# The order of GpSimd's helpers and of the routing steps within a batch of a pipelined attention and expert kernel

## The chip, the cores and the metric

The kernel runs on one core of one Trainium2 chip. The metric is the device time of one execution in microseconds (us). Engines are named as in the profile: PE is TensorE, PEld its weight load, DVE VectorE, ACT ScalarE, POOL GpSimd, SP SyncE, which only issues DMAs here.

## The reference

`x` is 8 x 512 x 256, the context 8 x 512 x 192. Cut to what is computed:

```python
x = x + tanh(g_xattn) * cross_attention(layernorm(x), ctx)       # 4 heads of 64, softmax over 512 keys
def ffn(z):                                                       # z = layernorm(x)
    gates = top2(softmax(ln(z) @ router_w.T + router_b))          # 2 of 8 experts, weights renormalised
    ys = [gelu(ln_e(z) @ W1[e].T + B1[e]) @ W2[e].T + B2[e] for e in range(8)]
    return sum_e(gates[:, e] * ys[e])
x = x + tanh(g_ffn) * ffn(x)
```

## The kernel before, in words

The program has two parts. The first handles attention and routing, one **batch** of 512 tokens at a time, 8 batches (b = 0 to 7). The second runs the experts on tiles of 256 tokens, sorted by expert through DRAM. The change touches only the first.

Float32 products are made of three float16 products: a value is split into a high part (ACT rounds it) and a low part (DVE or POOL subtracts). A "low part" below is that subtraction.

A batch is 16 **units**, u = 0 to 15, one for each block of 128 queries and each head. In a unit PE transposes the probabilities of unit u (`turn`, L1139), computes the scores of unit u + 2 (`scores`), and weighs the values with the probabilities of unit u - 1 (`weigh`, L1148). ACT takes the exponential and the high part of the turned probabilities; DVE takes the row maximum (L1661) and their low part (L1531). PE, ACT and DVE each run their list in program order.

Between these, each unit can carry **side steps**, placed by the table `UNIT_OF` (L270): the projections for batch b + 1 (`xT0/1` transposes of normalised x, `k0/1`, `q0/1`, `v0/1`) and the finish of batch b - 1 (`oT0/1` transposes of the attention output, `out0/1` its projection with the residual, `zT0/1` transposes of the normalised result, `logits` of the router, `prefix` the counts that give every token its row in its expert's region). `oT0` of unit 1 is PE's first side step of a batch, and it waits for the last normalisation of the attention output by DVE (L1671, in unit 0). Other tables place the rest: `AT` (L275) the statistics, normalisations and gates, `ROUTE` (L283) the twelve short routing steps of DVE (`routing`, L1423: logits to top two and their one-hot codes). `route(u, k)` runs a list of them at one of four gaps of a unit, between DVE's larger instructions. `NEEDS` (L284) makes `q0` wait for the low part of `xT1`, and `logits` for that of `zT1`.

POOL has one list for a batch, in `batch` at L749. Its parts are:
- `ctx_low` (L695): low part of the context of b + 1, wanted by `k0`.
- `residual` (L700): adds the output bias to the residual rows `x2`, wanted by `out0` on DVE (L1472).
- `w1_scale` (L722) and `w1_low` (L717): two pieces of the first expert weight.
- `scale_of_z` (L709 to L712) and `scale_of_x` (L688 to L691): the scale of a layer norm from statistics that DVE has made. `scale_of_x(b + 2)` waits for `ln_stats`, and this is raised after DVE's last `bn_aggr` (L1359) of the same batch. `AT["x_stats"]` puts that in unit 9:

```python
def scale_of_x(b):
    pool.wait_ge(ln_stats, b + 1)
```

- `turned_low` (L741): low part of `xT0/1` and of `zT0/1`, after ACT has copied the bank (L851).
- `scatter` (L733): 8 indirect DMAs that send the rows of a batch to their experts' regions. It works on batch b - 2.

The waits of PE on this are in two lines:

```python
if step.needs:
    from_turned, count = step.needs
    pe.wait_ge(turned_lo if from_turned else side_done, count)
```

The last batch (b = 7) has other lists and makes no projections.

Of the kernel before, what the change touches and what calls it, by code (L numbers as in the profile page):

```python
# [38 lines left out]
def build(nc, x, ctxT, g_xattn, g_ffn, WqT, WkT, WvT, WoT, bo, rls, rlb, rwT, rb, els, elb, w1T, b1, w2T, b2, out):  # L39
    B, S, D = x.shape  # L40
# [33 lines left out]
    with ExitStack() as stack:  # L74
# [30 lines left out]
        def qk():  # L105
# [137 lines left out]
        z_stats = sem("z_stats")  # L243
# [24 lines left out]
        PRE = ["xT0", "xT1", "k0", "k1", "q0", "q1", "v0", "v1"]  # L268
        POST = ["oT0", "oT1", "out0", "out1", "zT0", "zT1", "logits", "prefix"]
        UNIT_OF = {"oT0": 1, "oT1": 1.5, "xT0": 2, "out0": 2.5, "xT1": 3, "out1": 3.5, "k0": 5, "k1": 6, "q0": 7, "q1": 8,  # L270
                   "zT0": 9.5, "zT1": 10, "v0": 11, "logits": 12, "v1": 13, "prefix": 14}

        BOTH = list(UNIT_OF)

        AT = {"ctx_high": 0, "z_norm": (7, 7, 8, 8), "gap": 14, "w1_high": (4, 5), "x_stats": (6, 7, 8, 9), "x_norm": (13, 14, 14, 15),  # L275
              "z_stats": (3, 3, 4, 4), "o_norm": (5, 9, 13), "w1_first": (5, 6, 11, 12)}
        LAST_W2_HIGH = {0: (2,), 2: (3,), 3: (4,), 4: (5,), 5: (6,), 6: (7,), 9: (8,), 10: (9,), 11: (10,), 14: (11, 12)}
        LAST_W2_LOW = {1: (2,), 3: (3,), 4: (4,), 5: (5,), 6: (6,), 7: (7,), 10: (8,), 11: (9,), 12: (10,), 14: (11,)}
        FIRST_W2 = {7: 0, 9: 1}
        X_AHEAD = 2  # L280


        ROUTE = {(12, 3): (0, 1, 2, 3), (13, 0): (4, 5, 6, 7), (13, 1): (8, 9, 10, 11)}  # L283
        NEEDS = {"q0": "xT1", "logits": "zT1", "out0": "oT1"}  # L284


        TURNED = ("xT", "zT")
# [3 lines left out]
        class Step:  # L291
# [1 line left out]

            def __init__(self, name, turned, bank, n, k, hi, bank_before, needs):
                self.taken = int(UNIT_OF[name])
                self.name, self.unit, self.bank, self.n, self.k, self.hi = name, UNIT_OF[name], bank, n, k, hi
# [4 lines left out]
        def numbered(names, n0, turned0, own0, hi0, kinds=TURNED, banks=2):  # L303


            steps, turned, own, hi, at = [], turned0, own0, hi0, {}
            for i, name in enumerate(names):
                is_turned = name.rstrip("01") in kinds
                before = steps[i - banks] if i >= banks else None
                bank_before = (side_done, own0 - 1 + i)  # L310
                if before:
                    bank_before = (side_done, before.k + 1) if not before.turned else (turned_lo, before.k + 1) if n0 == 0 else (turned_copied, before.k - 1)
                elif n0 == 0:
                    bank_before = (side_done, 0)
                at[name] = (is_turned, (turned if is_turned else own) + 1)
                steps.append(Step(name, is_turned, i % banks, n0 + i, turned if is_turned else own, hi, bank_before, at.get(NEEDS.get(name))))
# [10 lines left out]
        def steps_of(b):  # L327


            if isinstance(b, int) and b == 0:  # L330
                return numbered(PRE, 8, 2, 6, 6)
            names = POST if isinstance(b, int) and b == B - 1 else BOTH
            return numbered(names, b * 16, b * 4, b * 12, b * 8 + 4)

        def wait(eng, s, n):

# [80 lines left out]
        def w1_pieces(b):  # L417

            return range(4) if b == 0 else range(2 * b + 2, min(2 * b + 4, PIECES))
# [235 lines left out]
        def _(pool):  # L655
# [91 lines left out]
            scale_of_x(1)  # L747

            def batch(b, par):  # L749
                final = b == B - 1  # L750
                if not final:
                    ctx_low(b + 1)
                    if b == 0:
                        pool.wait_ge(gates_done, 1)
                        residual(0)
                    if b > 1:
                        residual(b - 1)
                else:
                    residual(b - 1)
                    scatter(b - 2, (0,))  # L760
                for n in w1_pieces(b)[:2]:
                    w1_scale(n, n % 2)
                if b > 0:
                    scale_of_z(b - 1)
                for step in steps_of(b):
                    if step.kind == "xT":
                        turned_low(step)
                if final:
                    scatter(b - 2, (1,))
                for n in w1_pieces(b)[:2]:  # L770
# [11 lines left out]
                for n in w1_pieces(b)[2:]:  # L782
# [49 lines left out]
        def _(act):  # L832
# [83 lines left out]
            def batch(b, par):  # L916
                first, final = isinstance(b, int) and b == 0, isinstance(b, int) and b == B - 1
                for u in range(UNITS):
# [31 lines left out]
                    if u == AT["gap"] and not first:  # L950
                        gap(b - 1)

            def gap(b):
# [383 lines left out]
        def _(v):  # L1337
# [177 lines left out]
            def batch(b, par):  # L1515
                first, final = isinstance(b, int) and b == 0, isinstance(b, int) and b == B - 1

                def route(u, gap_in_unit):

                    if not first:  # L1520
                        for n in ROUTE.get((u, gap_in_unit), ()):
                            routing(b - 1, n)

                for u in range(UNITS):
# [8 lines left out]
                    if u in AT["o_norm"]:  # L1533
                        normalise(b, AT["o_norm"].index(u), par)
# [339 lines left out]
```

## Time and profile before

| | |
|---|---|
| median of 3 runs | 759.29 us (759.21 to 760.83) |
| the profiled execution's own time | 760.34 us |
| its span, first to last instruction | 758.6 us |
| PE, PEld busy | 93%, 78% |
| DVE, ACT, POOL busy | 78%, 60%, 47% |
| batches b = 1 to 6 | from 68.96 to 303 us, some 39 us each |
| mean granted TensorE clock | 0.992 of 2.4 GHz |

A row of a timeline reads: start in us from the span's start, duration in us, engine, line of the source, operation, output <- inputs, count; in square brackets how long the engine was idle before it and which instruction ended that idle time. Successive instructions of one engine overlap in their records by a fraction of a tenth of a us.

### The profile page before, as it was taken

How to read it: one execution, taken by the hardware profiler on the slowest of the kernel's cores; microseconds unless marked ns; L12 is line 12 of the kernel's file. 1: busy time of each engine (PE TensorE's matmuls, PEld its weight loads, DVE VectorE, ACT ScalarE, POOL GpSimd, SP SyncE). 2: the span in 40 equal slices, each digit the busy share in tenths (PEclk: the TensorE clock that was granted, in tenths of full speed). 3: DMA queues.
4: the chain of work that ended last, by engine and by line, in shares of the span. 5: the costliest groups of instructions: out<-in, count | busy, mean ns of one | idle time of the engine just before them, and what ended most of it. 6: DMA issues, size and time to landing. Idle time of an engine off the chain costs nothing.

```text
span 758.6 us, 22693 instructions
## 1 busy us (share of the span) xinstructions
PE 705.3 (93%) x7282; PEld 593.1 (78%) x7283; DVE 590.3 (78%) x1423; ACT 451.9 (60%) x913; POOL 359.1 (47%) x297
## 2 busy tenths in 40 slices
PE   8778989898989899979999999999899999999994
PEld 6646676766666667878889989888889888889884
DVE  5788898989898988987678787777677767777763
ACT  3769888888888888877655533433434323333421
POOL 3487546777778686545226413322223053322333
PEclk9999999999999999989999999999999999999998
DMA  8754443636372727775235523345333843323313
GB/s 216 218 117 129 130 117 97 205 89 212 86 216 65 210 71 210 216 237 162 44 50 171 97 41 58 49 105 154 100 44 52 257 60 52 50 48 42 56 18 39
DMA packets 69300, 86.98 MB, mean 115 GB/s; under 512 B 7776, under 2 KB 62304, under 8 KB 69024
## 3 DMA queue, kind: packets, MB, share of 16 engines
q1 hardware_dynamic: 55696, 67.63, 31.8%
q0 software_dynamic: 13520, 18.23, 14.5%
q8 instruction: 52, 0.85, 0.5%
q14 instruction: 32, 0.26, 0.1%
HBM read 44.25 MB, written 29.00 MB: 97 GB/s over the span
## 4 chain that ended last, share of the span: by engine, by line
PE 51%; DVE 16%; ACT 9%; issue 9%; POOL 7%; DMA 5%; DVEq 1%; SPq 0%; ACTq 0%; POOLq 0%
PE psum L1059 46%; DVE neg_max L1661 3%; DVE arena L1531 2%; POOL arena L741 2%; ACT arena L910 2%; DMA rows_r<-expert_rows 2%; ACT arena L928 2%; PE psum L1082 2%; PE psum L1195 1%; PE psum L1145 1%; POOL expert_rows L733 1%; DMA acc_rows<-v_y,y_idx 1%; DVE arena L1565 1%; DMA out<-v_y,y_idx 1%; DVEq L387 1%
## 5 line engine op out<-in xcount | busy, mean ns | idle before, releaser
L986 ACT ACTIVATE late<-psum,b_s 128x256 f32<-128x256 f32 (+1 forms) x320 | 125.1, 451 | 140.3 <-PE psum L1059 140.2
L1059 PE MATMUL psum<-arena,late 128*128 x1728 | 194.6, 273 | 0.7 <-issue 0.4
L1059 PE MATMUL psum<-v_z,w_hi 128*128 128x256 f16 (+1 forms) x1248 | 186.3, 262 | 4.3 <-DVE v_z L1695 4.0
L1059 PEld LDWEIGHTS psum<-arena,late 128*128 128x128 f16 x1728 | 168.8, 98 | 20.6 <-issue 1.4
L1059 PE MATMUL psum<-v_z,w_lo 128*128 128x256 f16 x496 | 135.2, 273 | 0.0
L804 POOL DMA_INDIRECT acc_rows<-v_y,y_idx x40 | 65.1, 1627 | 148.1 <-DVE v_y L1742 124.1
L1059 PEld LDWEIGHTS psum<-v_z,w_hi 128*128 x1248 | 116.1, 98 | 17.7 <-issue 6.2
L1716 DVE TENSOR_TENSOR late<-late 128x512 f16<-128x512 f32 x144 | 98.8, 693 | 8.3 <-ACT late L999 4.5
L804 POOL DMA_INDIRECT out<-v_y,y_idx x30 | 47.5, 1585 | 111.4 <-DVE v_y L1742 67.3
L910 ACT ACTIVATE arena<-psum,neg_max 128x512 f32<-128x512 f32 x128 | 88.5, 692 | 12.4 <-DVE neg_max L1661 12.4
L1661 DVE TENSOR_REDUCE neg_max<-psum 128x1 f32<-128x512 f32 x128 | 87.0, 681 | 3.9 <-PE psum L1059 2.9
L1531 DVE TENSOR_TENSOR arena<-psum,arena 128x512 f16<-128x512 f32 x112 | 76.6, 684 | 15.1 <-ACT arena L928 14.7
L1145 PE MATMUL psum<-ident,arena 128*128 128x128 f32 x512 | 80.7, 280 | 6.3 <-ACT arena L910 6.1
L928 ACT ACTIVATE arena<-psum 128x512 f16<-128x512 f32 (+1 forms) x128 | 77.3, 604 | 6.0 <-PE psum L1145 5.8
L1059 PE MATMUL psum<-arena 128*128 128x512 f16 x256 | 76.0, 379 | 0.8 <-DMA arena<-arena 0.8
L914 ACT ACTIVATE v_z<-v_z 128x512 f16<-128x512 f32 x35 | 22.0, 629 | 83.3 <-DVE v_z L1686 83.3
L1714 DVE CAST late<-late 128x512 f16<-128x512 f32 x108 | 46.4, 430 | 24.6 <-ACT late L986 20.3
L1145 PEld LDWEIGHTS psum<-ident,arena 128*128 128x128 f32 x512 | 55.2, 141 | 9.8 <-ACT arena L910 6.9
L1059 PEld LDWEIGHTS psum<-v_z,w_lo 128*128 x496 | 48.5, 98 | 5.7
L1686 DVE TENSOR_SCALAR v_z<-psum,els_s,elb_s 128x256 f32<-128x256 f32 (+1 forms) x80 | 37.3, 512 | 18.7 <-issue 17.1
L1059 PEld LDWEIGHTS psum<-v_y,arena 128*128 128x128 f16 (+1 forms) x704 | 40.8, 118 | 12.7 <-DVE arena L1531 6.6
L722 POOL TENSOR_SCALAR stage<-stage 128x1024 f32<-128x1024 f32 x16 | 44.7, 2802 | 4.2 <-DMA stage<-in_w1T 3.6
(242 smaller groups left out, 1179.8 us busy)
## 6 DMA issues: line engine op xcount, KB each, us to landing
arena<-arena SPq DMA_DIRECT2D x92, 128.0 KB, 2.4
rows_r<-expert_rows SPq DMA_DIRECT2D x32, 260.0 KB
stage<-in_w1T SPq DMA_DIRECT2D x16, 512.0 KB, 6.1
arena<-in_x SPq DMA_DIRECT2D x8, 512.0 KB, 4.2
late<-in_x SPq DMA_DIRECT2D x8, 512.0 KB, 4.9
late<-in_w2T SPq DMA_DIRECT2D x8, 512.0 KB, 5.5
acc_rows<-late SPq DMA_DIRECT2D x8, 512.0 KB, 3.2
stage<-in_w2T SPq DMA_DIRECT2D x8, 512.0 KB, 6.3
```

Of the source, the lines that this page charges most:

```text
L722: pool.tensor_scalar(stage[s][:, :], stage[s][:, :], W_SCALE, None, ALU.mult).then_inc(stage_scaled, 1)
L804: pool.indirect_dma_start(to, bass.IndirectOffsetOnAxis(ap=y_idx[par][:, s:s + 1], axis=0), y_out[par][:, s, :], None, compute_op=ALU.add) ...
L910: act.activation(prob[t], bank_s[t], ACT.Exp, bias=neg_max[:, t:t + 1]).then_inc(exp_done, 1)
L928: act.activation(pT[t] if final else pT_hi[t], bank_t[t], ACT.Copy).then_inc(pT_hi_done, 1)
L986: last = act.activation(hid[:, m, cols], bank_h[m][:, cols], ACT.Gelu, bias=b1_s[:, bass.ds(e * HC + 2 * m + i, 1)], scale=1.0 / W_SCALE)
L1059: last = pe.matmul(dst, a, b_, start=start and i == 0, stop=stop and i == len(pairs) - 1)
L1145: last = pe.transpose(bank_t[t][:, k * P:(k + 1) * P], prob[t][:, k * P:(k + 1) * P], ident[:, :])
L1531: v.tensor_tensor(pT_lo[t], bank_t[t], pT_hi[t], ALU.subtract).then_inc(pT_lo_done, 1)
L1661: v.tensor_reduce(neg_max[:, t:t + 1], bank_s[t], AX.X, ALU.max, negate=True).then_inc(max_done, 1)
L1686: last = v.tensor_scalar(z_aff[:, c, s * wide:(s + 1) * wide], bank[:, c * TILE + s * wide:c * TILE + (s + 1) * wide], els_s[:, col], elb_ ...
L1714: v.tensor_copy(h_hi[h][:, cols], hid[:, m, :]).then_inc(h_hi_done, 1)
L1716: v.tensor_tensor(h_lo[h][:, cols], hid[:, m, :], h_hi[h][:, cols], ALU.subtract).then_inc(h_lo_done, 1)
```

## The change

It changes the order within a batch, and nothing in what is computed.

- POOL, batches 0 to 6: `residual` comes ahead of `ctx_low` (b > 1) and has a new wait, for the slots of batch b - 2 (`rows_ready`). The two low parts of x are taken one behind each of the two scalings of w1; before, they came behind both and behind `scale_of_z`. `scale_of_x` and the first four of the eight sends of batch b - 2 come ahead of the low parts of z, the other four stay behind them. Before, the low parts of z came first, then `scale_of_x`, then all eight sends.
- DVE, ACT and PE, batches 1 to 6: the routing steps, which stood in units 12 and 13, are spread over units 12 to 14; `prefix` and the gates (`gap`) go from unit 14 to 15; the normalisation of the third block (`o_norm`) goes from unit 13 to 14.
- The last batch keeps its tables under names of their own (`LAST_ROUTE`, `LAST_O_NORM`, `LAST_GAP`, `LAST_UNIT`). There, `residual` gets the new wait too.

```diff
-                   "zT0": 9.5, "zT1": 10, "v0": 11, "logits": 12, "v1": 13, "prefix": 14}
+                   "zT0": 9.5, "zT1": 10, "v0": 11, "logits": 12, "v1": 13, "prefix": 15}
...
-        AT = {"ctx_high": 0, "z_norm": (7, 7, 8, 8), "gap": 14, "w1_high": (4, 5), "x_stats": (6, 7, 8, 9), "x_norm": (13, 14, 14, 15),
-              "z_stats": (3, 3, 4, 4), "o_norm": (5, 9, 13), "w1_first": (5, 6, 11, 12)}
+        AT = {"ctx_high": 0, "z_norm": (7, 7, 8, 8), "gap": 15, "w1_high": (4, 5), "x_stats": (6, 7, 8, 9), "x_norm": (13, 14, 14, 15),
+              "z_stats": (3, 3, 4, 4), "o_norm": (5, 9, 14), "w1_first": (5, 6, 11, 12)}
+        LAST_O_NORM, LAST_GAP = (5, 9, 13), 14
...
-        ROUTE = {(12, 3): (0, 1, 2, 3), (13, 0): (4, 5, 6, 7), (13, 1): (8, 9, 10, 11)}
+        ROUTE = {(12, 3): (0, 1, 2, 3), (13, 0): (4, 5), (13, 1): (6, 7), (14, 0): (8, 9), (14, 1): (10, 11)}
...
             def batch(b, par):
-                final = b == B - 1
-                if not final:
+                final, pieces = b == B - 1, w1_pieces(b)
+                if b > 1:
+                    pool.wait_ge(rows_ready, b - 1)
+                    residual(b - 1)
+                if final:
+                    scatter(b - 2, (0,))
+                else:
                     ctx_low(b + 1)
...
-                    if b > 1:
-                        residual(b - 1)
-                else:
-                    residual(b - 1)
-                    scatter(b - 2, (0,))
-                for n in w1_pieces(b)[:2]:
-                    w1_scale(n, n % 2)
+                xT, zT = ([step for step in steps_of(b) if step.kind == kind] for kind in ("xT", "zT"))
+                for n in range(2):
+                    if not final:
+                        w1_scale(pieces[n], n)
+                        turned_low(xT[n])
                 if b > 0:
                     scale_of_z(b - 1)
-                for step in steps_of(b):
-                    if step.kind == "xT":
-                        turned_low(step)
...
-                for step in steps_of(b):
-                    if step.kind == "zT":
-                        turned_low(step)
                 if b + X_AHEAD < B:
                     scale_of_x(b + X_AHEAD)
-                for n in w1_pieces(b)[2:]:
+                if b > 1 and not final:
+                    scatter(b - 2, (0,))
+                for step in zT:
+                    turned_low(step)
+                for n in pieces[2:]:
                     w1_low(n, n % 2)
                 if b > 1 and not final:
-                    scatter(b - 2)
+                    scatter(b - 2, (1,))
```

How the instructions stand, at the two places that the prediction speaks of. In these rows `arena<-rows_r` is a low part of x, `late<-rows_r` one of z, `w_lo` a low part of w1, `DMA expert_rows` a send. After the change the lines are numbered 3 or 4 higher.

POOL, from the low parts of z of batch 2 to those of batch 3, before:

```order
L741 TENSOR_TENSOR late<-rows_r,late 128x512 [waits turned_copied,turned_hi] x2
L688 TENSOR_TENSOR rs<-mv,minus 128x4 [waits ln_stats,ln_done]
...
L733 DMA expert_rows<-rows_b,slot_i 35072x260 [waits rows_sent,rows_ready,gates_written]
L733 DMA expert_rows<-rows_b,slot_i 35072x260 x7
L695 TENSOR_TENSOR arena<-arena 96x1024 [waits ctx_hi_done]
L700 TENSOR_TENSOR late<-late,tanh_bo 128x1024 [waits xres_loaded]
L722 TENSOR_SCALAR stage<-stage 128x1024 [waits stage_in0]
L722 TENSOR_SCALAR stage<-stage 128x1024 [waits stage_in1]
L709 TENSOR_TENSOR rs<-mv,minus 128x4 [waits z_stats]
...
L741 TENSOR_TENSOR arena<-rows_r,arena 128x512 [waits turned_copied,turned_hi] x2
L717 TENSOR_TENSOR w_lo<-stage,w_hi 128x1024 [waits stage_hi] x2
```

And with the change, from the last sends of batch 2's list to those of batch 3's:

```order
L736 DMA expert_rows<-rows_b,slot_i 35072x260 x4
L703 TENSOR_TENSOR late<-late,tanh_bo 128x1024 [waits xres_loaded,rows_ready]
L698 TENSOR_TENSOR arena<-arena 96x1024 [waits ctx_hi_done]
L725 TENSOR_SCALAR stage<-stage 128x1024 [waits stage_in0]
L744 TENSOR_TENSOR arena<-rows_r,arena 128x512 [waits turned_copied,turned_hi]
L725 TENSOR_SCALAR stage<-stage 128x1024 [waits stage_in1]
L744 TENSOR_TENSOR arena<-rows_r,arena 128x512 [waits turned_copied,turned_hi]
...
L720 TENSOR_TENSOR w_lo<-stage,w_hi 128x1024 [waits stage_hi] x2
L691 TENSOR_TENSOR rs<-mv,minus 128x4 [waits ln_stats,ln_done]
...
L736 DMA expert_rows<-rows_w,slot_i 35072x260 [waits rows_sent,rows_ready,gates_written]
L736 DMA expert_rows<-rows_w,slot_i 35072x260 x3
L744 TENSOR_TENSOR late<-rows_r,late 128x512 [waits turned_copied,turned_hi] x2
L736 DMA expert_rows<-rows_w,slot_i 35072x260 x4
```

The low parts of x now stand ahead of `scale_of_z`, and the wait for `ln_stats` and four sends now stand ahead of the low parts of z.

PE's `prefix` (its first matmul is `hot,before`) stands right behind the first scores of the next batch, in unit 14, before:

```order
L1059 MATMUL psum<-arena 128x512 [waits q_placed,k_placed,exp_done]
L1059 MATMUL psum<-arena 128x512
L1059 MATMUL psum<-hot,before 128x8 [waits gap_done,side_done]
```

With the change a `weigh`, a `turn` and a `scores` (all of the next unit's start) come between these scores and `prefix`.

## Rows read from the trace of the kernel before

**Rows 1.** Who waited for whom on PE: us in total, times, longest us.
```profile
PE psum L1059 <- DVE arena L1531: 11.2, 16, 2.1
PE psum L1059 <- DVE hot L1441: 7.1, 7, 2.5
PE psum L1059 <- POOL arena L741: 4.9, 7, 0.8
PE psum L1082 <- DVE late L1671: 3.7, 7, 0.7
```

**Rows 2.** Timeline of PE, batch 4: `oT0`, `q0`, first and last `logits`, next `scores`, `prefix`, next `oT0`.
```profile
186.09 0.63 PE L1082 MATMUL psum<-ident,late 128*128 128x128 f32 x4 [0.53 <-DVE late L1671]
...
201.51 1.46 PE L1059 MATMUL psum<-arena,wqo 128*128 128x512 f16 x6 [0.75 <-POOL arena L741]
...
213.37 0.17 PE L1059 MATMUL psum<-rw_hi,late 128*128 128x8 f16 x1
...
213.95 0.17 PE L1059 MATMUL psum<-rw_hi,late 128*128 128x8 f16 x1
...
214.81 0.59 PE L1059 MATMUL psum<-arena 128*128 128x512 f16 x2
...
218.78 0.17 PE L1059 MATMUL psum<-hot,before 128*128 128x8 f16 x1 [0.80 <-DVE hot L1441]
...
225.16 0.63 PE L1082 MATMUL psum<-ident,late 128*128 128x128 f32 x4 [0.53 <-DVE late L1671]
```

**Rows 3.** Timeline of DVE, batch 4: last `bn_aggr` of x, logits, the next row maximum.
```profile
210.02 0.38 DVE L1359 BATCH_NORM_AGGREGATE mv<-stats 128x2 f32<-128x6 f32 x4 [0.16 <-DVE stats L1354]
...
214.78 0.18 DVE L1398 SCALAR_TENSOR_TENSOR logit<-psum,rbias 128x32 f32<-128x32 f32 x1
...
215.76 0.68 DVE L1661 TENSOR_REDUCE neg_max<-psum 128x1 f32<-128x512 f32 x1
```

**Rows 4.** Timeline of POOL, batch 4: low parts of x, of w1, of z, `scale_of_x`, sends.
```profile
199.09 2.27 POOL L741 TENSOR_TENSOR arena<-rows_r,arena 128x512 f16<-128x512 f32 x2
201.32 4.23 POOL L717 TENSOR_TENSOR w_lo<-stage,w_hi 128x1024 f16<-128x1024 f32 x2
209.38 1.16 POOL L741 TENSOR_TENSOR late<-rows_r,late 128x512 f16<-128x512 f32 x1 [3.83 <-ACT rows_r L851]
211.42 1.15 POOL L741 TENSOR_TENSOR late<-rows_r,late 128x512 f16<-128x512 f32 x1 [0.88 <-ACT rows_r L851]
212.53 0.20 POOL L688 TENSOR_TENSOR rs<-mv,minus 128x4 f32<-128x4 f32 x1
...
214.44 0.20 POOL L691 TENSOR_TENSOR rs<-rs 128x4 f32<-128x4 f32 x1 [0.18 <-POOL rs L690]
215.62 1.11 POOL L733 DMA_INDIRECT expert_rows<-rows_b,slot_i  x1 [0.98 <-issue]
...
219.58 0.96 POOL L733 DMA_INDIRECT expert_rows<-rows_b,slot_i  x1 [0.30 <-issue]
```

**Rows 5.** Who waited for whom, all engines: `scale_of_x` on DVE's statistics.
```profile
POOL rs L688 <- DVE mv L1359: 14.0, 2, 11.4
```

**Rows 6.** Timeline of PE, last batch: its longest wait between batch 1 and the experts.
```profile
335.41 0.17 PE L1059 MATMUL psum<-hot,before 128*128 128x8 f16 x1 [2.53 <-DVE hot L1441]
```

**Rows 7.** Busy us by stretch and engine; PEclk is the granted clock.
```profile
334.00:336.00 2.00, 0.59 (x16) 0.62 (x17) 1.79 (x10) 2.00 (x4) 0.00 (x0) 1.00 1.09 368
336.00:338.00 2.00, 2.00 (x19) 2.00 (x18) 1.81 (x6) 1.50 (x5) 0.00 (x0) 0.87 0.52 166
...
342.00:344.00 2.00, 1.68 (x8) 1.70 (x9) 2.00 (x4) 0.93 (x2) 1.84 (x1) 0.50 0.43 94
344.00:346.00 2.00, 2.00 (x19) 1.71 (x17) 1.96 (x5) 1.75 (x4) 1.39 (x3) 0.92 0.55 189
...
752.00:754.00 2.00, 0.00 (x0) 0.00 (x0) 0.00 (x0) 0.00 (x0) 0.95 (x1) 0.97 0.66 71
```

**Rows 8.** The same view, batch 4 as a whole.
```profile
186.00:225.00 39.00, 35.45 (x422) 26.64 (x422) 34.70 (x86) 33.59 (x64) 29.48 (x27) 1.00 0.53 147
```

More of the change, by code:

```diff
@@ L280, in build @@
         X_AHEAD = 2
-        ROUTE = {(12, 3): (0, 1, 2, 3), (13, 0): (4, 5, 6, 7), (13, 1): (8, 9, 10, 11)}
+        ROUTE = {(12, 3): (0, 1, 2, 3), (13, 0): (4, 5), (13, 1): (6, 7), (14, 0): (8, 9), (14, 1): (10, 11)}
+        LAST_ROUTE = {(12, 3): (0, 1, 2, 3), (13, 0): (4, 5, 6, 7), (13, 1): (8, 9, 10, 11)}
+        LAST_UNIT = {"prefix": 14}
         NEEDS = {"q0": "xT1", "logits": "zT1", "out0": "oT1"}
@@ L291, in build, with __init__ @@
         class Step:
-            def __init__(self, name, turned, bank, n, k, hi, bank_before, needs):
-                self.taken = int(UNIT_OF[name])
-                self.name, self.unit, self.bank, self.n, self.k, self.hi = name, UNIT_OF[name], bank, n, k, hi
+            def __init__(self, name, turned, bank, n, k, hi, bank_before, needs, units):
+                self.taken = int(units[name])
+                self.name, self.unit, self.bank, self.n, self.k, self.hi = name, units[name], bank, n, k, hi
                 self.turned = turned
@@ L301, in __init__, with numbered @@
                 self.bank_before, self.needs = bank_before, needs
-        def numbered(names, n0, turned0, own0, hi0, kinds=TURNED, banks=2):
+        def numbered(names, n0, turned0, own0, hi0, kinds=TURNED, banks=2, units=UNIT_OF):
             steps, turned, own, hi, at = [], turned0, own0, hi0, {}
@@ L315, in numbered @@
                 at[name] = (is_turned, (turned if is_turned else own) + 1)
-                steps.append(Step(name, is_turned, i % banks, n0 + i, turned if is_turned else own, hi, bank_before, at.get(NEEDS.get(name))))
+                steps.append(Step(name, is_turned, i % banks, n0 + i, turned if is_turned else own, hi, bank_before, at.get(NEEDS.get(name)), units))
                 turned += is_turned
@@ L332, in steps_of @@
             names = POST if isinstance(b, int) and b == B - 1 else BOTH
-            return numbered(names, b * 16, b * 4, b * 12, b * 8 + 4)
+            return numbered(names, b * 16, b * 4, b * 12, b * 8 + 4, units={**UNIT_OF, **LAST_UNIT} if b == B - 1 else UNIT_OF)
         def wait(eng, s, n):
@@ L755, in batch @@
                         residual(0)
-                    if b > 1:
-                        residual(b - 1)
-                else:
-                    residual(b - 1)
-                    scatter(b - 2, (0,))
-                for n in w1_pieces(b)[:2]:
-                    w1_scale(n, n % 2)
+                xT, zT = ([step for step in steps_of(b) if step.kind == kind] for kind in ("xT", "zT"))
[3 more added lines that the diff above has]
+                        turned_low(xT[n])
                 if b > 0:
                     scale_of_z(b - 1)
-                for step in steps_of(b):
-                    if step.kind == "xT":
-                        turned_low(step)
                 if final:
                     scatter(b - 2, (1,))
-                for n in w1_pieces(b)[:2]:
+                for n in pieces[:2]:
                     w1_low(n, n % 2)
@@ L774, in batch @@
                     pool.memset(v_last[:, :, :, HD:HDS], 1.0).then_inc(values_one, 1)
-                for n in w1_pieces(b)[2:]:
+                for n in pieces[2:]:
                     w1_scale(n, n % 2)
-                for step in steps_of(b):
-                    if step.kind == "zT":
-                        turned_low(step)
                 if b + X_AHEAD < B:
                     scale_of_x(b + X_AHEAD)
-                for n in w1_pieces(b)[2:]:
+                if b > 1 and not final:
+                    scatter(b - 2, (0,))
+                for step in zT:
+                    turned_low(step)
+                for n in pieces[2:]:
                     w1_low(n, n % 2)
                 if b > 1 and not final:
-                    scatter(b - 2)
+                    scatter(b - 2, (1,))
             over_batches(pool, batch)
@@ L949, in batch @@
                             w2_high(n)
-                    if u == AT["gap"] and not first:
+                    if u == (LAST_GAP if final else AT["gap"]) and not first:
                         gap(b - 1)
@@ L1520, in route @@
                     if not first:
-                        for n in ROUTE.get((u, gap_in_unit), ()):
+                        for n in (LAST_ROUTE if final else ROUTE).get((u, gap_in_unit), ()):
                             routing(b - 1, n)
@@ L1532, in batch @@
                     route(u, 1)
-                    if u in AT["o_norm"]:
-                        normalise(b, AT["o_norm"].index(u), par)
+                    if u in (LAST_O_NORM if final else AT["o_norm"]):
+                        normalise(b, (LAST_O_NORM if final else AT["o_norm"]).index(u), par)
                     elif u == 0 and not first:
```

## The prediction

> **What bounds the kernel now.** I read the busy shares first, then PE's waits, then one batch on each engine, batch 4, since batches 2 to 5 repeat one another within a few hundredths of a us. The attention part is bound by nothing that is idle much: in 39.00 us of batch 4 PE is busy 35.45, DVE 34.70, ACT 33.59, POOL 29.48 [rows 8]. PE's waits tell where it is not its own master [rows 1]: 4.9 us for POOL's low part of x (seven waits, one a batch from 0 to 6), 7.1 us in `prefix` for DVE's last routing step, 11.2 us for the low parts of the turned probabilities, 3.7 us at `oT0`. The timeline of batch 4 shows their order [rows 2]: 0.75 us at `q0` in unit 7, then 0.80 at `prefix`, then 0.53 at `oT0`. The reader is to see two halves. From `oT0` to about unit 9 PE sets the pace, so a wait removed there is time gained. From the logits to the next `oT0` DVE sets it: it takes the logits at 214.78, though the last matmul of them ended at 213.95 + 0.17 = 214.12 [rows 2, 3]. All three of PE's later waits are on DVE, so moving one of them only moves the wait.
>
> I count in each batch from `oT0` on PE. Before, in batch 4 (start 186.09): `q0` at 15.42, `bn_aggr` done at 210.40, that is 24.31, `logits` at 27.28, the next `oT0` at 39.07 [rows 2, 3].
>
> **The change part by part.**
>
> *Low parts of x earlier.* Before, they end at 199.09 + 2.27 = 201.36 and `q0` starts at once behind them [rows 2, 4]. They stand behind both scalings and `scale_of_z`; between the scalings they would be done some 5 us earlier, since four tiny instructions that wait for DVE are no longer ahead. This removes 0.75 us in each of batches 1 to 6 and about 0.4 in batch 0 (the rest of the 4.9 [rows 1]). All that follows in the PE half moves up by 0.75, the statistics of x included: `bn_aggr` is done at 24.31 - 0.75 = 23.56, PE is at the logits at 27.28 - 0.75 = 26.53.
>
> *Residual first.* It only ends a DVE wait under `out0`, at a place where PE does not wait for DVE: nothing. Its new wait, for slots made in unit 15, ends before the batch's first out-projection is due. If it came late it would cost DVE, not PE, at first. I take 0, with -1 to +1 us over the kernel.
>
> *Routing in units 12 to 14, prefix in 15, third normalisation in 14.* The same DVE instructions stand in another order within the DVE half. PE's 0.80 us at `prefix` turns into longer waits at the low parts or at `oT0`, which only DVE's sum decides. Nothing by itself; at most 7.1 - 2.5 = 4.6 us over six batches if these waits were all real (the longest, 2.5 us, is in the last batch, which keeps its order) [rows 1, 6].
>
> *`scale_of_x` and four sends ahead of the low parts of z.* This is the part that decides. Before, the low parts of z ran as soon as ACT had copied the bank, and the second ended at 211.42 + 1.15 = 212.57, only 0.8 us before the logits that need it [rows 2, 4]. `scale_of_x` ran behind them, at 212.53, by when DVE's statistics had been done for 2 us [rows 3, 4]. Now it stands ahead, and it cannot start before `bn_aggr` of unit 9. That it does wait where it comes early is seen elsewhere in this trace, 11.4 us in one case [rows 5]. So, in batches 2 to 5:
> - `bn_aggr` done at 23.56, POOL starts 0.2 later, 23.75 (estimated from the small gaps between two engines in these rows);
> - `scale_of_x` takes 212.53 to 214.64, that is 2.11: 25.86;
> - four sends with the gap ahead of them, 214.64 to 219.58 + 0.96 = 220.54: 5.90, done at 31.76 [rows 4];
> - two low parts of z back to back, 2.27 as the pair of x takes: 34.03;
> - PE starts 0.15 later (201.36 to 201.51 at `q0`): logits at 34.2 and not 26.53. **A PE wait of 7.6 us, four times.**
>
> Who is behind it: on PE's list the `weigh`, `turn` and `scores` of the next units, so ACT and DVE run dry within a unit. From there the DVE half has to be run in full: 39.07 - 27.28 = 11.79 before. DVE starts it fresh, but its next row maximum has to wait for scores that PE makes behind the logits: they end at 214.81 + 0.59 = 215.40, 2.03 after the logits' start, where DVE came to it at 215.76, 2.39 after it [rows 2, 3]. So only some 0.3 is won: 11.5. The next `oT0` is at 34.2 + 11.5 = 45.7, **+6.6 us a batch**.
>
> *The clock.* The granted clock is 1.00, so 2.4 GHz, in the whole of batch 4 [rows 8]. The one place where it falls before the end is in the last batch, after PE waited 2.53 us: it falls to 0.50 (1.2 GHz) near 337.5 (a mean of 0.87 over 336 to 338 is 1.48 us at 1.00 and the rest at 0.50) and is back near 344.3 (0.92 over 344 to 346), 6.8 us in all, although PE is busy nearly throughout [rows 6, 7]. Once PE has run out of work it falls again, near 753.9 [rows 7]. A wait of 7.6 us is three times the one at 335, so I expect a fall in each of the four waits. Part of the low stretch lies in the wait, where it costs nothing. I take 5 us of it behind the wait, at half speed: 2.5 us of PE work lost, and with PE at half speed PE, not DVE, sets the pace there, so nearly all of it counts. Bounds: 0 if the clock holds, 5 if it stays low for 10 us. The Trainium skill (TensorE: Matmul & The Clock Gate, section "HAM oscillation — how this bites in real kernels") tells of a kernel whose PE waits at every tile and starts each tile at the lower clock. By that rule the fall comes in each of the four batches; without it the sum would be 10 us less. The trace agrees as far as it goes, with its one fall and its 6.8 us.
>
> *The other batches.* Batch 1 has `scale_of_x` ahead of the low parts but no sends: 25.86 + 2.27 + 0.15 = 28.3 against 27.28 before, less the 0.3: +0.7. Batch 6 has four sends but no `scale_of_x`: two low parts of w1 take 4.23, and they and the sends (5.9) start from about 13 and end near 23, about when ACT's copy is there; no wait, and the 0.75 of `q0` is gained. Batch 0: -0.4. The last batch: 0.
>
> **Sum.** 4 x (6.6 + 2.5) + 0.7 - 0.75 - 0.4 = 36.4 - 0.45 = +35.95. On the profiled execution's own 760.34 us that is 796.3; that execution stood 1.05 above the median, so I give **795**.
>
> **The rivals.**
>
> 1. *The same stall at full clock.* 4 x 6.6 - 0.45 = +26, so 785. For it: most of the low stretch may fall into the wait. Against: 337.5 to 344.3, with PE busy.
>
> 2. *Faster: POOL gets to the low parts of z in time.* One mechanism: the gap of 3.83 + 0.88 us in which POOL waits for ACT's copy [rows 4] takes up four sends, and `q0` no longer waits. Then 4.9 us are gained [rows 1], 755 to 754. It decides if the low parts of z are done by 26.5. Against it, the sends alone take 5.9 and the gap is 4.7; above all `scale_of_x` is ahead, which alone puts the start of the first send past 26. It would need statistics that are there before unit 9, or sends of under 0.2 us.
>
> 3. *The clock stays low for long.* If it stood at 0.50 for 20 us behind each wait, the DVE half and the first units of the next batch would run at half PE speed: 10 us a batch lost and not 2.5, so 825. The Trainium skill (same page, section "🔬 Part 4: PE-mode transpose") says that transposes do not count as PE activity for the clock; this kernel has four in each unit, so by this rule the clock might come back late. Against: it holds 1.00 over a whole batch full of transposes, and came back after 6.8 us in the last one [rows 7, 8].
>
> 4. *No change.* It would take a gain in routing that pays for the stall; no row offers the 26 us or more.
>
> **How the numbers follow.** Stall with a lower clock: 0.72. Stall at full clock: 0.17. Long low clock: 0.06. Faster: 0.04. Within 0.2% (about 1.5 us, and about what a measurement of this kernel can tell from no change): 0.01. The range takes in the stall at full clock less 0.5 us a batch for my hand-kept chain (785 - 2 = 783), and on the other side 5 us of loss a batch (795 + 10 = 805). That leaves out the long low clock and the gain. Slower: 0.72 + 0.17 + 0.06 = 0.95.
>
> **What the changed profile would show.** PE's wait at the first matmul of `logits`, put down to POOL's low part, 7 to 8 us in batches 2 to 5, 1 to 2 us in batch 1, none in batch 6. The wait at `q0` gone. A wait of POOL's `scale_of_x` on `bn_aggr` in batches 1 to 5, about 6 us each. PE's wait at `prefix` gone, with the waits on DVE's low parts of about the same sum. Batches 2 to 5 some 48 us long, batches 1 and 6 near 39. The granted clock at 0.50 for some us behind each of the four waits. I am wrong if batches 2 to 5 stay under 40 us, or if PE waits at the logits but for less than 5 us; if the waits are 7 to 8 us and the batches are shorter than 46 us, then the clock was my error.

## The result and the profile after

The changed kernel takes 795.93 us (median of 4 runs, 794.06 to 797.95) against 759.25 us for the kernel before on the same chip, a ratio of 1.048 (95% interval 1.045 to 1.051). The profiled execution took 797.95 us, its span is 796.2 us against 758.6.

Who waited for whom on PE, the kernel after (us in total, times, longest us), which answers to [rows 1]:

```profile
PE psum L1063 <- POOL late L744: 30.7, 5, 7.5
PE psum L1063 <- DVE hot L1445: 7.2, 7, 2.6
PE psum L1086 <- DVE late L1675: 5.9, 7, 1.0
...
PE psum L1063 <- DVE arena L1535: 4.0, 3, 1.8
```

The first line is new: PE waits for the low part of z. The wait for the low part of x is gone. The wait at `prefix` (`hot`) has kept its size, those at the low parts of the probabilities have shrunk from 11.2 to 4.0 us, and that at `oT0` has grown.

Timeline of PE, the kernel after: `logits` of batches 1 and 2, then batch 4 from its `oT0` to the next, which answers to [rows 2], then `oT0` of batch 6, a wait in batch 6, and `oT0` of the last batch:

```profile
98.42 0.17 PE L1063 MATMUL psum<-rw_hi,late 128*128 128x8 f16 x1 [1.53 <-POOL late L744]
...
143.58 0.17 PE L1063 MATMUL psum<-rw_hi,late 128*128 128x8 f16 x1 [7.32 <-POOL late L744]
...
205.06 0.63 PE L1086 MATMUL psum<-ident,late 128*128 128x128 f32 x4 [0.97 <-DVE late L1675]
...
239.10 0.17 PE L1063 MATMUL psum<-rw_hi,late 128*128 128x8 f16 x1 [7.51 <-POOL late L744]
...
248.50 0.17 PE L1063 MATMUL psum<-hot,before 128*128 128x8 f16 x1 [0.78 <-DVE hot L1445]
...
252.96 0.63 PE L1086 MATMUL psum<-ident,late 128*128 128x128 f32 x4 [0.89 <-DVE late L1675]
...
300.62 0.63 PE L1086 MATMUL psum<-ident,late 128*128 128x128 f32 x4 [0.98 <-DVE late L1675]
...
332.46 0.59 PE L1063 MATMUL psum<-arena 128*128 128x512 f16 x2 [1.28 <-DMA arena<-arena]
...
339.02 0.63 PE L1086 MATMUL psum<-ident,late 128*128 128x128 f32 x4 [0.69 <-DVE late L1675]
```

Batch 4 is 252.96 - 205.06 = 47.90 us long and was 39.07. Its logits start at 34.04 us of the batch and started at 27.28.

`q0` starts at 14.51 us of the batch and started at 15.42. It and the scores ahead of it, before and after:

```profile
200.16 0.59 PE L1059 MATMUL psum<-arena 128*128 128x512 f16 x2
```

```profile
219.14 0.59 PE L1063 MATMUL psum<-arena 128*128 128x512 f16 x2
219.57 1.46 PE L1063 MATMUL psum<-arena,wqo 128*128 128x512 f16 x6
```

Timeline of POOL, the kernel after, the stretch that answers to [rows 4]: the end of the low parts of w1 (218.05 + 4.23 = 222.28), the wait for the statistics, `scale_of_x`, four sends, the two low parts of z.

```profile
218.05 4.23 POOL L720 TENSOR_TENSOR w_lo<-stage,w_hi 128x1024 f16<-128x1024 f32 x2
228.64 0.20 POOL L691 TENSOR_TENSOR rs<-mv,minus 128x4 f32<-128x4 f32 x1 [6.36 <-DVE mv L1363]
...
231.75 1.11 POOL L736 DMA_INDIRECT expert_rows<-rows_b,slot_i  x1 [0.99 <-issue]
...
235.70 0.96 POOL L736 DMA_INDIRECT expert_rows<-rows_b,slot_i  x1 [0.30 <-issue]
236.69 2.26 POOL L744 TENSOR_TENSOR late<-rows_r,late 128x512 f16<-128x512 f32 x2
```

POOL stands idle for 6.36 us with four sends behind that wait, and the low parts of z end at 238.95, 0.15 before PE starts.

Busy us by stretch, the kernel after, batch 4 (PE, PEld, DVE, ACT, POOL, then the granted clock), which answers to [rows 7]:

```profile
232.00:234.00 2.00, 0.00 (x0) 0.00 (x0) 0.92 (x2) 0.72 (x2) 1.69 (x2) 1.00 1.06 271
234.00:236.00 2.00, 0.00 (x0) 0.00 (x0) 0.00 (x0) 0.00 (x0) 1.39 (x3) 0.76 1.04 350
238.00:240.00 2.00, 0.90 (x30) 0.93 (x31) 0.08 (x1) 0.00 (x0) 1.83 (x2) 0.50 0.05 19
240.00:242.00 2.00, 2.00 (x17) 1.50 (x15) 0.86 (x5) 0.50 (x1) 1.39 (x3) 0.50 0.26 87
244.00:246.00 2.00, 2.00 (x22) 1.65 (x20) 0.74 (x4) 1.08 (x3) 0.00 (x0) 0.68 0.19 67
```

By 235 the clock is at 0.50 (a mean of 0.76 over 234 to 236 is 1.04 us at 1.00), and it is back at about 245.3 (0.68 over 244 to 246), 10.2 us in all, 6.2 of them behind the wait. During the wait ACT and DVE run dry too.

Where the 37.6 us of span come from, by the starts of `oT0` (before 68.96, 108.00, 264.19 and 302.02 for batches 1, 2, 6 and the last; after 70.36, 109.72, 300.62 and 339.02): +1.40 up to batch 1, +0.32 in batch 1, **+34.71 in batches 2 to 5**, +0.57 in batch 6, +0.60 behind. In the last batch PE waits 2.57 us at `prefix` (2.53 before), and the clock is then at 0.50 for 10.2 us, from 371.57, where it was for 6.8.

### The profile page after: what moved, and what is told of

The parts are those of the page before. It is cut to its first block, busy times and chain, and to the rows that moved or that the text cites. A ratio compares the mean times of both kernels' runs of the same rounds, so it can differ in the third digit from the quotient of the medians.

```text
span 796.2 us, 22699 instructions
## 1 busy us (share of the span) xinstructions
PE 721.0 (91%) x7282; PEld 605.7 (76%) x7283; DVE 591.9 (74%) x1423; ACT 451.6 (57%) x913; POOL 360.2 (45%) x297
## 4 chain that ended last, share of the span: by engine, by line
PE 60%; DVE 10%; ACT 8%; issue 7%; DMA 7%; POOL 5%; DVEq 1%; SPq 1%; ACTq 0%; POOLq 0%
PE psum L1063 53%; PE psum L1149 4%; PE psum L1086 2%; POOL expert_rows L736 2%; DMA rows_r<-expert_rows 2%; ACT arena L914 2%; PE psum L1199 2%; DVE neg_max L1665 2%; DMA arena<-arena 1%; POOL late L744 1%; ACT arena L932 1%; DVE arena L1535 1%; DMA acc_rows<-v_y,y_idx 1%; ACT late L885 1%; POOL rs L693 1%
## 5 line engine op out<-in xcount | busy, mean ns | idle before, releaser
L1063 PEld LDWEIGHTS psum<-v_z,w_hi 128*128 x1248 | 116.1, 98 | 17.4 <-issue 6.0
L1149 PE MATMUL psum<-ident,arena 128*128 128x128 f32 x512 | 85.1, 291 | 6.4 <-ACT arena L914 5.5
L1063 PE MATMUL psum<-arena 128*128 128x512 f16 x256 | 79.7, 395 | 1.9 <-DMA arena<-arena 1.9
L1149 PEld LDWEIGHTS psum<-ident,arena 128*128 128x128 f32 x512 | 58.5, 148 | 10.7 <-ACT arena L914 7.3
L1063 PEld LDWEIGHTS psum<-v_y,arena 128*128 128x128 f16 (+1 forms) x704 | 43.1, 122 | 8.3 <-DVE arena L1535 1.3
```

Source lines behind the costliest of these rows:

```text
L1063: last = pe.matmul(dst, a, b_, start=start and i == 0, stop=stop and i == len(pairs) - 1)
L1149: last = pe.transpose(bank_t[t][:, k * P:(k + 1) * P], prob[t][:, k * P:(k + 1) * P], ident[:, :])
```

## The experiments

The ratios are to the kernel before, run on the same chip with them, with their 95% intervals. "A batch" is the distance between two `oT0` on PE in the profiled execution.

**The tail of POOL's list as it was**, all the rest of the change kept:

```diff
-                if b + X_AHEAD < B:
-                    scale_of_x(b + X_AHEAD)
-                if b > 1 and not final:
-                    scatter(b - 2, (0,))
                 for step in zT:
                     turned_low(step)
+                if b + X_AHEAD < B:
+                    scale_of_x(b + X_AHEAD)
+                if b > 1 and not final:
+                    scatter(b - 2, (0,))
```

> The changed kernel with one part undone: the low parts of z again ahead of the norm scale of x and of all sends (which stay in two calls of four). Theory (the stall is made by what stands ahead of the low parts of z): PE's wait at the logits is gone in batches 1 to 5, the clock stays at 1.00 there, and of 36.7 us about 37 to 42 come back, so 754 to 759 us. Rival (the routing spread over three units, prefix in unit 15 and the residual's new wait also cost something): clearly above 760 us.

755.4 us, ratio 0.991 (0.988 to 0.994). Batches 1 to 4 take 37.7 to 37.8 us. Timeline of PE, two successive `oT0` of this kernel:

```profile
182.86 0.63 PE L1086 MATMUL psum<-ident,late 128*128 128x128 f32 x4 [0.82 <-DVE late L1675]
...
216.12 0.17 PE L1063 MATMUL psum<-hot,before 128*128 128x8 f16 x1 [0.72 <-DVE hot L1445]
218.67 0.66 PE L1149 MATMUL psum<-ident,arena 128*128 128x128 f32 x4 [0.27 <-ACT arena L914]
220.58 0.63 PE L1086 MATMUL psum<-ident,late 128*128 128x128 f32 x4 [0.83 <-DVE late L1675]
```

220.58 - 182.86 = 37.72 us. With the logits at 209.22, the way from them to the next `oT0` is 11.36 us. PE does not wait at the logits. So the loss lies wholly in the tail, and the rest of the change is a gain of 1.3 us a batch in batches 1 to 4, more than the 0.75 given for `q0`.

**The tail alone**, on the kernel before:

```diff
+                if b + X_AHEAD < B:
+                    scale_of_x(b + X_AHEAD)
+                if b > 1 and not final:
+                    scatter(b - 2, (0,))
                 for step in steps_of(b):
                     if step.kind == "zT":
                         turned_low(step)
-                if b + X_AHEAD < B:
-                    scale_of_x(b + X_AHEAD)
...
-                    scatter(b - 2)
+                    scatter(b - 2, (1,))
```

> The kernel before with one part of the change alone: norm scale of x and four sends ahead of the low parts of z in GpSimd's list; residual, low parts of x, routing, prefix and gates as before. Theory: the whole loss comes with it, and a little more, since the 0.75 us at q0 stay: PE's wait at the logits 7 to 8 us in batches 2 to 5, about 2 us in batch 1, 796 to 801 us. Rival (the parts only hurt together, for instance through the later rows_ready): under 790 us.

804.0 us, ratio 1.055 (1.052 to 1.058), above what was expected. The four long batches are as expected, 47.8 to 48.0 us with waits of 7.2 to 7.3; the clock is at 0.50 for 6.8 us in each. Two others are longer. Batch 1 takes 41.92 us: behind its wait of 1.52 us the clock falls for 3.4 us, from 98.44. Batch 6 takes 41.14. In it one short instruction of DVE is long. DVE and POOL there:

```profile
333.29 2.59 DVE L1416 TENSOR_TENSOR tmp<-tmp,code 128x32 f32<-128x32 f32 x1
```

```profile
333.47 2.35 POOL L700 TENSOR_TENSOR late<-late,tanh_bo 128x1024 f32<-128x1024 f32 x1
```

It ends when POOL's residual ends. The last two experiments below take that up.

**The norm scale behind, the four sends still ahead:**

```diff
-                if b + X_AHEAD < B:
-                    scale_of_x(b + X_AHEAD)
                 if b > 1 and not final:
                     scatter(b - 2, (0,))
                 for step in zT:
                     turned_low(step)
+                if b + X_AHEAD < B:
+                    scale_of_x(b + X_AHEAD)
```

> The changed kernel with only the norm scale of x put back behind the low parts of z; the four sends stay ahead of them. Theory (the sends fit into the time in which GpSimd waits for ScalarE's copy of z's transposes, and it is the wait for the statistics of unit 9 that pushes them out of it): the sends start near 17.5 us of the batch and end near 23, PE's wait at the logits is under 0.5 us, 754 to 759 us. Rival (the sends, 5.9 us, are the cause by themselves): waits of 5 us and more at the logits, above 780 us.

754.98 us, ratio 0.990 (0.988 to 0.993). Timeline of POOL in a batch whose `oT0` is at 183.07:

```profile
200.47 1.10 POOL L736 DMA_INDIRECT expert_rows<-rows_b,slot_i  x1 [0.17 <-issue]
...
204.40 0.96 POOL L736 DMA_INDIRECT expert_rows<-rows_b,slot_i  x1 [0.30 <-issue]
205.46 1.16 POOL L744 TENSOR_TENSOR late<-rows_r,late 128x512 f16<-128x512 f32 x1
```

The sends run from 17.4 to 22.3 us of the batch and the first low part of z follows at 22.4; PE does not wait at the logits. Half of the sends ahead costs nothing, and gains nothing against the tail as it was: batches 1 to 4 take 37.7 to 37.8 us in both. What hurt was the wait for the statistics in front of them.

**The four sends behind, the norm scale still ahead:**

```diff
                 if b + X_AHEAD < B:
                     scale_of_x(b + X_AHEAD)
-                if b > 1 and not final:
-                    scatter(b - 2, (0,))
                 for step in zT:
                     turned_low(step)
+                if b > 1 and not final:
+                    scatter(b - 2, (0,))
```

> The changed kernel with only the four sends put back behind the low parts of z; the norm scale of x stays ahead of them. Theory: batches 1 to 5 all look like batch 1 of the changed kernel, a wait of 1.5 us at the logits, the clock stays at 1.00, each batch 0.3 to 1 us longer than without it: 757 to 762 us. Rival (the wait for the statistics alone makes most of the loss): above 770 us.

769.2 us, ratio 1.010 (1.006 to 1.013), between the bounds of the theory and those of the rival: the wait is as the theory says, 1.52 to 1.78 us in five batches, but a batch takes 41.0 to 41.3 us, 3.3 more than without it. The stretch behind one of these waits (the logits start at 220.73):

```profile
220.00:222.00 2.00, 1.27 (x37) 1.30 (x38) 0.69 (x4) 0.40 (x1) 1.69 (x2) 0.87 1.07 287
222.00:224.00 2.00, 2.00 (x10) 1.30 (x9) 0.69 (x4) 0.60 (x1) 1.53 (x2) 0.50 1.00 382
224.00:226.00 2.00, 2.00 (x25) 1.65 (x23) 1.78 (x6) 0.24 (x1) 1.39 (x3) 0.77 0.36 127
```

The clock falls here as well, for 3.4 us in each of the five batches. Batch 1 of the changed kernel has the same wait, 1.53 us, with the clock at 1.00 throughout, and takes 39.36 us. So the wait of 1.5 us costs 1.6, and the 3.4 us at half speed 1.7 more. The next kernel bears this out: its batch 1 has the same list as that of the changed kernel and the same wait (1.52 us, the logits at 96.24), but there the clock falls for 3.4 us, and the batch takes 40.86 us:

```profile
98.00:100.00 2.00, 2.00 (x12) 1.33 (x10) 1.76 (x6) 0.48 (x1) 0.00 (x0) 0.53 0.69 270
```

**PE busy in the wait:**

```diff
+                if kind == "logits" and 1 < b + 1 < B - 2:
+                    for _ in range(110):
+                        pe.matmul(dst[:, 0:P], ones[:, :], ones[:, :], start=True, stop=True)
                 if step.needs:
```

> The changed kernel, with 110 matmuls of 128 columns on a constant tile put on TensorE ahead of the wait at the logits in batches 2 to 5 (they write the bank that the logits then overwrite, so no result changes). The wait itself cannot end earlier, only TensorE is busy in it. Theory (the clock makes 2.5 us of each long batch's loss): the granted clock stays at 1.00 in these batches, from the logits to the next oT0 11.3 to 11.6 us instead of 13.9, each batch 45.1 to 45.5 us instead of 47.7, so 9 to 10 us less in all, ratio to the kernel before 1.035 to 1.038. Rival (the restart of the pipeline, not the clock, makes the 2.5 us): no change, 1.048.

785.1 us, ratio 1.032 (1.029 to 1.035), somewhat better than the bounds given. Stretches around one of the waits, the logits at 233.01:

```profile
228.00:230.00 2.00, 2.00 (x39) 2.00 (x37) 0.00 (x0) 0.00 (x0) 1.39 (x3) 1.00 0.99 275
...
232.00:234.00 2.00, 0.99 (x37) 1.00 (x37) 0.19 (x1) 0.00 (x0) 1.83 (x2) 1.00 0.23 77
234.00:236.00 2.00, 2.00 (x22) 1.64 (x19) 1.63 (x7) 0.60 (x1) 1.39 (x3) 1.00 0.23 83
```

The clock holds, DVE and ACT wait as long as before, and the four batches take 44.9 to 45.3 us, each 2.6 to 2.7 less than in the changed kernel. From the logits at 233.01 to the next `oT0` at 244.31 are 11.3 us, about the 11.36 of the kernel without the stall, where the changed kernel has 13.86. That separates the two parts of the loss: the stall, and the lower clock behind it.

**The tables alone**, on the kernel before (the diffs of `UNIT_OF`, `AT` and `ROUTE`, with those of the last batch):

> The kernel before with the tables of the change alone (routing over units 12 to 14, prefix and gates in 15, third normalisation in 14; the last batch as before), GpSimd's list as before. In the kernel with the tail put back a batch takes 37.73 us, 1.31 less than before, and only 0.75 is the wait at q0. Theory A (the DVE half gives the rest): batches of 38.5 to 38.7 us, 2 to 3 us less in all, ratio about 0.996. Theory B (the tables are worth nothing and the rest comes with GpSimd's list): 39.04 us a batch, ratio 1.000.

763.25 us, ratio 1.004 (1.002 to 1.006): slightly slower, against both theories, although batches 1 to 4 take 38.6 to 38.8 us, as theory A says. Batch 6 takes 40.31, and PE waits 3.12 us at the last `oT0`. DVE and POOL of this kernel, ahead of it:

```profile
298.61 2.62 DVE L1460 CAST slot_i<-slot_f 128x8 int32<-128x8 f32 x1
```

```profile
298.84 2.35 POOL L703 TENSOR_TENSOR late<-late,tanh_bo 128x1024 f32<-128x1024 f32 x1
```

A cast of 0.17 us takes 2.62 and ends with POOL's residual. Moving `prefix` to unit 15 has put the two side by side.

**The head of POOL's list alone** (residual first with its wait, low parts of x between the scalings), tables and tail as before:

> The kernel before with the head of GpSimd's list alone (residual first with its new wait, low parts of x between the scalings of w1), tables and tail as before. Theory A of the run with the tables alone says 38.2 to 38.3 us a batch, 5 us less in all, ratio 0.993 to 0.995; theory B says 37.7 us, 8 us less, ratio 0.989 to 0.991.

755.7 us, ratio 0.993 (0.990 to 0.995). Batches 1 to 5 take 38.11 to 38.17 us, within 0.1 us of theory A. The head brings 0.90 to 0.93 us a batch; in batches 1, 2 and 4 this and the 0.4 of the tables make the 1.3 of the two together.

**The changed kernel with the statistics of x earlier:**

```diff
-        AT = {... "x_stats": (6, 7, 8, 9), ...
+        AT = {... "x_stats": (5, 5, 6, 6), ...
```

> The changed kernel with the statistics of x taken in units 5 and 6 instead of 6 to 9, nothing else. Theory (the start of the logits is the sum from the end of the statistics, or from the end of the low parts of w1 if that is later, over norm scale, four sends and two low parts): the norm scale starts near 17.3 us of the batch without a wait, the logits near 27.6 instead of 34.0, with 1 to 1.5 us of wait at the logits, batches of 39 to 41 us (41 if the clock falls), 759 to 772 us. Rival (the sends ahead are enough to block the low parts for long): the wait stays above 4 us.

756.5 us, ratio 0.995 (0.993 to 0.998), better than the bounds given. POOL's norm scale starts at 17.2 us of batch 4 without a wait, and the logits at 27.6. The wait at the logits is 0.80 to 1.11 us in batches 2 to 5 and none in batch 1, these four batches take 38.6 to 39.7 us and the clock does not fall in them. The list of the change is the same; only DVE's date for the statistics has moved.

**The tables alone with a wait** for the slots ahead of the residual in the last batch:

```diff
                 else:
+                    pool.wait_ge(rows_ready, b - 1)
                     residual(b - 1)
```

> The kernel with the tables alone, plus one line: GpSimd waits for rows_ready (the slots of batch 5, a cast of VectorE) before the residual of the last batch. Without it that cast took 2.62 us instead of 0.17, from 298.61, while GpSimd ran the residual from 298.84 to 301.19, and TensorE waited 3.12 us at oT0. Theory (the cast is held up by GpSimd's tensor operation): the cast takes 0.17 to 0.28 us, the wait at oT0 of the last batch is under 1 us, batch 6 takes 37 to 38 us instead of 40.3, and the whole 5 us less than the tables alone (2.5 us here and the lower clock behind it), ratio to the kernel before 0.995 to 0.999. Rival (the long cast is a record's error or has another cause): ratio 1.004 as without the line.

759.5 us, ratio 0.999 (0.997 to 1.000). The cast takes 0.17 us, POOL's residual comes behind it, batch 6 takes 37.89 us instead of 40.31, and 3.8 us are won by one wait (5 were expected):

```profile
299.18 0.17 DVE L1461 CAST slot_i<-slot_f 128x8 int32<-128x8 f32 x1
```

```profile
299.44 2.36 POOL L703 TENSOR_TENSOR late<-late,tanh_bo 128x1024 f32<-128x1024 f32 x1
```

What the tables gain adds up to 1.5 us in batches 1 to 5 (0.26 to 0.40 in each of the first four, 0.04 in the fifth); the interval of the whole does not tell that from nothing.

**No wait for the slots** in the version with the four sends ahead and the norm scale behind:

```diff
                 if b > 1:
-                    pool.wait_ge(rows_ready, b - 1)
                     residual(b - 1)
```

> The kernel with the four sends ahead and the norm scale behind (0.990 of the kernel before), without the new wait of the residual for the slots. There the residual started 2.87 us after the last send, at the end of the cast; without the wait it starts some 2.8 us earlier, while VectorE is in its last routing steps. Theory (VectorE's short operations on two SBUF inputs, or its cast, are held up by GpSimd's tensor operation): in batches 2 to 5 one routing instruction of VectorE takes up to 2.4 us instead of 0.2, batches of 38.5 to 40 us instead of 37.73, ratio 0.993 to 1.003. Rival (only the rare overlap with the cast hurts): 37.7 us, ratio 0.990.

772.8 us, ratio 1.017 (1.015 to 1.020), where it was 0.990. In each of batches 1 to 6 one routing instruction of DVE is long (1.77 us in batch 1, 2.73 to 2.76 in batches 2 to 5, 2.45 in batch 6), and PE waits 3.3 us at `prefix` in batches 2 to 5 instead of 0.7. DVE and POOL in batch 3:

```profile
181.92 2.75 DVE L1423 TENSOR_TENSOR hots<-code,top 128x32 f32<-128x32 f32 x1
```

```profile
182.24 2.36 POOL L703 TENSOR_TENSOR late<-late,tanh_bo 128x1024 f32<-128x1024 f32 x1
```

In batch 1, where POOL's residual is the first of the two to start:

```profile
97.44 0.19 DVE L1413 TENSOR_REDUCE top<-logit 128x4 f32<-128x32 f32 x1
97.67 1.77 DVE L1415 TENSOR_TENSOR tmp<-logit,top 128x32 f32<-128x32 f32 x1
```

```profile
97.04 2.35 POOL L703 TENSOR_TENSOR late<-late,tanh_bo 128x1024 f32<-128x1024 f32 x1
```

The range given was too low: the 2.6 us of delay bring a lower clock with them, 3.4 to 6.8 us in each of batches 2 to 5, and with it a batch takes up to 41.2 us.

## Why the prediction was right or wrong

**The stall: right.** Rebuilt from rows, the logits were to start at 34.2 us of the batch; they start at 33.7 to 34.0 in batches 2 to 5. The wait was to be 7.6 us; it is 7.2 to 7.5. The run with the tail undone, the one with the tail alone and the two with half of it show that it needs both parts: the sends alone cost nothing, the norm scale alone makes 1.5 us of wait, and in their order the wait for the statistics comes first and 5.9 us of sends behind it. The statistics moved to unit 6 take nearly all of it away. One reason given against the rival of a gain does not hold: that sends of 5.9 us cannot fit where POOL waits 3.83 + 0.88 us for ACT's copy. The head of the list ends 2.2 us earlier (the low parts of w1 at 17.22 us of batch 4, for 19.46 before), and with the norm scale out of the way the four sends fit.

**The clock: right in size, for the four batches.** Taken were 2.5 us a batch; with PE kept busy 2.6 to 2.7 come back. By the rule of the Trainium skill (TensorE: Matmul & The Clock Gate, section "HAM oscillation — how this bites in real kernels") each of these waits should bring the lower clock. The trace agrees: it did, four times, for 10.2 us each. The rival of a clock that stays low for 20 us did not come: the longest stretch is 10.2 us.

**The routing, priced at nothing: wrong.** The step that failed reads "moving one of them only moves the wait". The tables take about 0.4 us off most batches. PE's waits for DVE from `prefix` to `oT0`, 0.80 + 0.55 + 0.65 + 0.53 before, are 0.72 + 0.83 and 0.27 on ACT in the version without the stall, so the sum has shrunk. From the logits to the next `oT0` PE takes 11.79 us before and 11.36 with the tables alone. The records of DVE's 36 instructions in that stretch cover 11.23 us before and 10.91 with the tables, so most of the gain is time in which DVE was at work and not a wait of DVE. Why the same instructions take less in the new order was not settled. The forecast that the wait at `prefix` would be gone was wrong too: it is 0.75 to 0.85 us in batches 2 to 5. And the waits at the low parts of the probabilities were to keep about their sum; they fell from 11.2 to 4.0 us, with those at `oT0` up from 3.7 to 5.9.

The 11.5 us that the prediction took for this half at full clock is near the 11.3 of the run with PE kept busy, but by luck. It gave 0.3 to DVE's fresh start behind the stall and nothing to the tables. Without a stall the half takes 11.36, so the fresh start is worth under 0.1, and the tables the 0.4.

**The low parts of x, priced at 0.75 us: too small.** The head alone brings 0.90 to 0.93 us a batch, and nearly all of it is at `q0`. Up to the scores ahead of `q0` PE is within 0.01 us of its times in the kernel before, and `q0` follows 0.91 us earlier. The idle time in its row is 0.75 us. But a matmul that waits for nothing starts 0.43 us behind the start of those scores, while their record lasts 0.59: the wait had cost the overlap of 0.16 as well. The residual's new place brought nothing that shows here, as given.

**The residual's new wait** is what the prediction saw no use in. It holds POOL's tensor operation off DVE's routing; without it the version with the norm scale behind loses 2.7%.

**The small terms.** Batch 1: +0.7 given, +0.32 found. Batch 6: -0.75 given, +0.57 found, with a wait of 1.28 us on a DMA (the placing of q and k) that was not there before. With the tail as it was this wait does not come, and batch 6 takes 36.95 us, 0.88 less than before; what brings it was not settled. Up to batch 1: -0.4 given, +1.40 found; in this execution the clock was at 0.50 from about 27 to 34 and from 57.5 to 61, where the kernel before had 1.00. Other kernels with the same prologue show one such stretch, two or none, and `oT0` of batch 1 between 66.4 and 70.4, so this is put down to the execution and not to the change. The clock alone does not explain it: four executions without such a stretch have this `oT0` at 66.42 to 69.46. These terms missed by 3.3 us together (with +0.60 behind the last `oT0`, where 0 was given), and the long batches by 1.7 us on the other side (34.71 for 36.4: the logits start up to 0.5 us earlier in the batch than given, and from them to the next `oT0` are 13.8 to 13.95 us for 14.0). That they partly cancel is why the median comes out within 1 us.

**The lowest time** is that of the changed kernel with the norm scale of x behind the low parts of z: 754.98 us, 0.990 of the kernel before (0.988 to 0.993), some 5.5% under the changed one. The one with the whole tail as before (0.991) and the one with the head alone (0.993) are as fast within their intervals.

## What to carry to other kernels

When work is moved ahead of something urgent on an in-order engine, look at the latest date among its inputs and not at its length: four sends of 5.9 us fitted into a gap, a norm scale of 2.1 us with a date in unit 9 did not. A wait that looks useless may hold two engines apart, so take one away only after looking at what then runs side by side. And price a stall of TensorE with the clock behind it: here 1.5 us of wait cost 1.6 or 3.3 us, and 7.2 to 7.5 us cost 10. Read what a wait costs from the starts of the instructions, since the idle time in a row leaves out the overlap that the wait takes away.

## What the runs showed of the hardware

**POOL's tensor operation holds up some of DVE's.** Short operations of DVE whose inputs are all in SBUF (a cast, and `TENSOR_TENSOR` of 32 elements with two inputs, 0.17 to 0.19 us otherwise) took 2.45 to 2.76 us beside POOL's residual of 2.35 us, in one case 1.77, and ended within 0.1 us of it. Not every operation of DVE is held up. The row maxima, which read PSUM, keep their 0.68 us beside the same residual in batch 4 of the kernel before. A `TENSOR_REDUCE` with one input in SBUF keeps its 0.19 us in batch 1 of the last experiment. Sends on POOL beside the routing did no harm (0.18 to 0.24 us for each step in batch 4 of the kernel before). The Trainium skill says in "SBUF — State Buffer" (section "Terms", "shared port pair") that DVE and GpSimd share a pair of ports under an exclusive lock, and the loser fully blocks. The trace agrees. All but one of the long records start up to 0.35 us ahead of POOL's, so there it is not seen whether DVE was at work before POOL took the ports. In batch 1 of the last experiment the order is plain: POOL starts at 97.04, the `TENSOR_TENSOR` of DVE 0.63 us later, and it ends at 99.44, 0.05 behind POOL.

**The clock fell on short waits as well.** After a wait of 1.5 to 1.8 us it fell in five batches out of five in one kernel. Three others have one such batch each, the same batch 1 with a wait of 1.52 or 1.53 us, and it fell in two of them and not in the changed kernel, so the length of the wait alone does not decide it. After waits of 0.80 to 1.11 us it did not fall in four batches. Each low stretch before the experts lasted 3.4, 6.8 or 10.2 us, and not by the length of the wait: the waits of 7.2 to 7.5 us have 10.2 us in the changed kernel and 6.8 in the one with the tail alone.
